# The residual sum of the fill on VectorE in one operation instead of on GpSimd in four passes

### What does this kernel compute?

```python
h = jnp.maximum(_layernorm(x, axis=-1), 0.0)
x = x + _L0_gnn_ref(h, adj, L0_gnn_W_fc, L0_gnn_W_attn)   # ends in elu(attn @ h)
h = jnp.maximum(_layernorm(x, axis=-1), 0.0)
x = x + _L1_gnn_ref(h, adj, ...)                          # three layers
...
for l in range(attn_w.shape[0]):      # in _L1_gnn_ref
    si = x @ attn_w[l, :d]
    sj = x @ attn_w[l, d:]
    scores = si[:, :, None] + sj[:, None, :] + attn_b[l]
    ...
    agg = jnp.einsum('bij,bjd->bid', attn, x)
    h = layernorm(x + agg, g1[l], beta1[l])
    ff = jax.nn.gelu(h @ W1[l] + b1[l], approximate=False) @ W2[l] + b2[l]
    x = layernorm(h + ff, g2[l], beta2[l])
```

### What does the change do?

In the fill (s < 0) the residual is added by VectorE in one operation over all four graphs, directly behind the elu sums and ahead of the dots for unit s + 3. GpSimd no longer adds it there. In the steps from 0 on nothing changes.

```diff
+                def early_residual():
+                    if v2 is not None:
+                        dve.wait_ge(elu_sum, st.nth0(v2))
+                        dve.wait_ge(xr_in, 16 * st.nth0(v2))
+                        dve.tensor_tensor(elu_r[:, :, :], elu_r[:, :, :], residual_x(v2)[:, :, :], ALU.add).then_inc(
+                            x1_ready, 1)
+
...
                     low_rows()
                     first_dots()
                     elu_sums()
+                    early_residual()
                     next_dots(range(T))
                     if sums_early:
                         mask_sums(v0)
...
                     made_root()
                     first_mask()
                     scaled_rows()
-                    residual_sum()
                     if -4 <= s <= -2:
                         low_halves(s + 4)
                     return
```

### What does the profiler show before the change?

How to read it: one execution, slowest core, us unless ns; L and a number is a source line. 1 busy time by engine, 2 the same in 40 slices (tenths; PEclk the granted TensorE clock), 3 DMA queues, 4 the chain that set the end, 5 groups by cost and what they waited for, 6 DMA issues and landing times.

```text
span 2790.3 us, 53432 instructions
## 1 busy us (share of the span) xinstructions
PE 2666.8 (96%) x16771; PEld 2393.1 (86%) x16868; DVE 2300.8 (82%) x8507; ACT 2147.7 (77%) x3982; POOL 1692.7 (61%) x2197
## 2 busy tenths in 40 slices
PE   3599999999999999999999999999999999999997
PEld 3488989898888898898888898989888998999997
DVE  6998888889888888888888888888988777777774
ACT  4588888878787878787878787878877776776774
POOL 5656655656766565666666665555666644544655
PEclk7699999999999999999999999999999999999999
DMA  6211122212222221212221212121223111111111
GB/s 206 89 65 50 65 76 65 71 61 86 84 95 69 67 73 52 80 65 82 80 96 60 80 65 77 57 79 50 97 80 99 54 52 52 35 52 52 50 63 53
DMA packets 118014, 201.34 MB, mean 72 GB/s; under 512 B 12736, under 2 KB 85472, under 8 KB 117728
## 3 DMA queue, kind: packets, MB, share of 16 engines
q1 hardware_dynamic: 117728, 197.87, 21.8%
HBM read 113.95 MB, written 83.89 MB: 71 GB/s over the span
## 4 chain that ended last, share of the span: by engine, by line
PE 70%; DVE 14%; POOL 7%; issue 5%; ACT 3%; DMA 0%; DVEq 0%; SPq 0%; POOLq 0%; ACTq 0%
PE bank L579 33%; PE bank L564 26%; PE ps_u L538 5%; DVE g_lo L927 3%; DVE st L901 3%; POOL xo L363 3%; PE ps_u L620 2%; PE ps_s L533 2%; POOL rs L1211 2%; POOL hb L363 2%; DVE ub L982 1%; DVE ub L1012 1%; PE ps_s L525 1%; DVE vb L896 1%; ACT g_hi L802 1%
## 5 line engine op out<-in xcount | busy, mean ns | idle before, releaser
L579 PE MATMUL bank<-w_hi,g_hi 128*128 128x256 f32 x3072 | 893.0, 291 | 18.9 <-DVE g_lo L927 18.2
L579 PE MATMUL bank<-w_hi,g_lo 128*128 128x256 f32 x3072 | 866.2, 282 | 0.0
L579 PE MATMUL bank<-w_lo,g_hi 128*128 128x256 f32 x3072 | 864.9, 282 | 0.0
L802 ACT ACTIVATE g_hi<-bank,b_eff 128x512 fp32r<-128x512 f32 x768 | 529.1, 689 | 433.1 <-PE bank L564 427.2
L927 DVE TENSOR_TENSOR g_lo<-bank,g_hi 128x512 fp32r<-128x512 f32 x768 | 517.5, 686 | 178.3 <-ACT bank L804 165.4
L564 PE MATMUL bank<-zt_hi,w_hi 128*128 128x512 f32 x1536 | 646.6, 421 | 6.9 <-DVE g_lo L927 3.6
L564 PE MATMUL bank<-zt_hi,w_lo 128*128 128x512 f32 x1536 | 607.1, 395 | 0.0
L564 PE MATMUL bank<-zt_lo,w_hi 128*128 128x512 f32 x1536 | 606.2, 395 | 0.0
L579 PEld LDWEIGHTS bank<-w_hi,g_hi 128*128 128x128 f32 x3072 | 579.9, 189 | 30.4 <-DVE g_lo L927 29.1
L579 PEld LDWEIGHTS bank<-w_lo,g_hi 128*128 128x128 f32 x3072 | 580.5, 189 | 0.8
L579 PEld LDWEIGHTS bank<-w_hi,g_lo 128*128 128x128 f32 x3072 | 579.6, 189 | 0.0
(11 more groups left out here) (96 smaller groups left out, 4251.4 us busy)
## 6 DMA issues: line engine op xcount, KB each, us to landing
xb<-x_scratch SPq DMA_DIRECT2D x88, 512.0 KB, 3.9
x_scratch<-xo SPq DMA_DIRECT2D x64, 512.0 KB, 4.7
xin<-in_x SPq DMA_DIRECT2D x38, 512.0 KB, 5.8
r_scratch<-elu_r SPq DMA_DIRECT2D x32, 512.0 KB, 3.0
xin<-r_scratch SPq DMA_DIRECT2D x32, 512.0 KB, 4.7
out<-xo SPq DMA_DIRECT2D x32, 512.0 KB, 3.3
m<-m_scratch SPq DMA_DIRECT2D x96, 128.0 KB, 3.8
x_scratch<-h SPq DMA_DIRECT2D x24, 512.0 KB, 2.9
```

What stands on the lines that cost most here:

```text
L579: mm = pe.matmul(y, g[:, c, r * P:(r + 1) * P], w[:, l, c, :], start=(c == 0 and n == 0), stop=(c == C - 1 and n == 2))
L802: act.activation(g_hi[:, c, :], block_in, ACT.Gelu, bias=bias).then_inc(g_hi_ready, 1)
```

### How fast was the old version?

| what | value |
|---|---|
| median of 3 runs | 2790.45 us (2789.67 to 2790.78) |
| profiled execution, its own time | 2792.42 us |
| its span | 2790.3 us |
| TensorE matmul busy | 2666.8 us, 96% |
| VectorE busy | 2300.8 us, 82% |
| ScalarE busy | 2147.7 us, 77% |
| GpSimd busy | 1692.7 us, 61% |

### Did it help?

The kernel needs nearly the same time, 0.17% less.

The changed kernel takes 2786.05 us (median of 22 runs, 2784.22 to 2787.59), the kernel before 2790.53 us (22 runs, 2788.47 to 2792.60). The ratio is 0.9983 with a 95% interval of 0.9977 to 0.9989, so the gain is 4.5 us. The profiled execution of the changed kernel took 2786.05 us, with a span of 2784.1 us.

A forecast was written before the change was run, and what follows sets the result against it. TensorE was taken to bound steady state, but the four fill steps to hang on transfers, short reductions and VectorE. Terms -2.2 + 0.8 + 0 - 1.0 = -2.4 us gave 2788.0 us, range 2784.5 to 2790.8.

The forecast's parts named there:

- Step -4: Fill step -4: load VectorE waits for lands some 4 us sooner, VectorE pays 1.15 us more; gain about 2.2 us.
- Step -3: Fill step -3: 1.15 us added, most contention stays, GpSimd's weight halves end about 2 us earlier; loss 0.8 us.
- Step -2: Fill step -2: 1.15 us added on VectorE's chain, but the row sums are freed; loss about none.
- Step -1: Fill step -1: four dots behind the elu sums save 0.5 us each against 1.15 us added; gain about 1 us.
- The rest of the kernel: Everything behind the four fill steps: starts earlier by their summed 2.4 us, passed on whole to the end.

### Why was the prediction right in direction and too small?

**The main cause.** The change makes the kernel 4.5 us faster (2790.53 to 2786.05 us, ratio 0.9983, 0.9977 to 0.9989). The traces show 4.8 us in the four fill steps before the first feed-forward. About 3.0 us come from step -4, in which GpSimd's four passes (5.11 us) held back two things the next norm needs: the load of group 3, queued behind the store of the summed rows, and GpSimd's own inverse root, queued behind its weight halves and mask. With the passes left on GpSimd and only these two moved ahead, 2.3 us of the 3.0 came; the other 0.7 us was not taken apart. The rest, 1.8 us, is contention: in steps -3 and -1 the passes slowed VectorE by more than the one operation costs that replaces them. The 3.0 us also hold some luck, as they are counted against one trace in which the load landed late; with other landings of the same load they would be 2.0 or 2.7 us, and the 2.3 us less by as much.

**Step -4, forecast 2.2 us, measured 3.0 us.** The prediction said that VectorE stood idle for a load that starts only after the passes, and that VectorE's own work would then be the limit. That held: with group 0's sum alone on VectorE the stretch shrank by 3.0 us and the others stayed. The term was mis-sized. The prediction had VectorE done with its biases (small operations on the scores) about 1.15 us later than the 50.3 us of before; the statistics behind them started at 50.55 us. VectorE's timeline, before and then after:

```profile
46.90 0.69 DVE L863 TENSOR_REDUCE small<-ps_s 128x4 f32<-128x512 f32 x1 [0.69 <-remote]
47.50 0.68 DVE L865 COPY small<-dots 128x4 f32<-128x4 f32 x1
```

```profile
44.50 3.41 DVE L848 SCALAR_TENSOR_TENSOR w_lo<-raw,g_col,w_hi 128x1024 fp32r<-128x1024 f32 x2
47.83 0.68 DVE L863 TENSOR_REDUCE small<-ps_s 128x4 f32<-128x512 f32 x1
48.43 0.15 DVE L865 COPY small<-dots 128x4 f32<-128x4 f32 x1
49.91 0.65 DVE L874 TENSOR_TENSOR cc<-small 128x4 f32<-128x4 f32 x1
```

Before, VectorE had waited for 0.7 us ahead of these biases, and the added operation fell in part into that gap. The biases themselves, with one of their small operations at 0.15 us and not 0.68 us, took 2.8 us where they had taken 3.4 us.

What the prediction did not see at all is GpSimd's order, in which it works off its instructions one behind the other. With the load issued ahead of the store and the passes left on GpSimd, the statistics came at 50.45 us but only 1.36 us reached the next step, since the root still stood behind passes, halves and mask until 55.41 us. With the roots put ahead of the mask as well, 2.3 us did. With the roots ahead alone, nothing came beyond a transfer that landed earlier. The changed kernel moves both at once. GpSimd's timeline, before and then after:

```profile
47.43 5.51 POOL L1218 TENSOR_TENSOR w_lo<-raw,w_hi 128x256 fp32r<-128x256 f32 x8
53.16 1.93 POOL L1257 TENSOR_SCALAR m_new<-m_new 128x512 bf16<-128x512 bf16 x1
55.82 1.04 POOL L1211 TENSOR_TENSOR rs<-ve,neg_half 128x4 f32<-128x4 f32 x1 [0.73 <-DVE ve L912]
```

```profile
42.66 8.56 POOL L1226 TENSOR_TENSOR w_lo<-raw,w_hi 128x256 fp32r<-128x256 f32 x8 [2.01 <-ACT w_hi L683]
51.44 1.93 POOL L1265 TENSOR_SCALAR m_new<-m_new 128x512 bf16<-128x512 bf16 x1
53.45 1.04 POOL L1219 TENSOR_TENSOR rs<-ve,neg_half 128x4 f32<-128x4 f32 x1
```

The halves start 4.8 us earlier and take 3 us longer, since VectorE's own halves and biases now run beside them. The root starts right behind the mask, without a bracket, 0.8 us after VectorE's variance was done; it ends at 54.49 us, as VectorE comes to the next step of the norm at 54.54 us. So both engines reach the norm together.

**Step -3, forecast a loss of 0.8 us, measured a gain of 1.05 us.** This is the step that failed. The prediction held that most contention stays, because the weight halves move into the dots and end only about 2 us earlier, which returns some 0.35 us of the 1.15 us added. The first half of that held. The dots did stay slow, and the added operation did delay what follows them: from the second elu sum to the mask sum behind the dots it was 8.26 us, 1.26 us more than before. But from there to the next statistics it was 6.24 us against 8.55 us, so 2.3 us were returned and not 0.35 us. VectorE's and GpSimd's timelines, before and then after:

```profile
65.07 0.69 DVE L1071 SCALAR_TENSOR_TENSOR elu_r<-ps_u,elu_r 128x512 f32<-128x512 f32 x1 [0.77 <-ACT ps_u L769]
72.07 1.20 DVE L942 TENSOR_TENSOR m_new<-adj_i,eye_i 128x512 bf16<-128x512 int32 x1
73.20 3.41 DVE L848 SCALAR_TENSOR_TENSOR w_lo<-raw,g_col,w_hi 128x1024 fp32r<-128x1024 f32 x2
77.13 0.77 DVE L867 TENSOR_SCALAR small<-dots,ab_col 128x4 f32<-128x4 f32 x1
80.62 1.40 DVE L901 BATCH_NORM_STATS2 st<-xin 128x6 f32<-128x256 f32 x4
```

```profile
61.97 0.69 DVE L1071 SCALAR_TENSOR_TENSOR elu_r<-ps_u,elu_r 128x512 f32<-128x512 f32 x1 [0.77 <-ACT ps_u L769]
70.23 1.20 DVE L942 TENSOR_TENSOR m_new<-adj_i,eye_i 128x512 bf16<-128x512 int32 x1
71.35 2.47 DVE L848 SCALAR_TENSOR_TENSOR w_lo<-raw,g_col,w_hi 128x1024 fp32r<-128x1024 f32 x2
72.75 2.86 POOL L1265 TENSOR_SCALAR m_new<-m_new 128x512 bf16<-128x512 bf16 x1
74.35 0.21 DVE L867 TENSOR_SCALAR small<-dots,ab_col 128x4 f32<-128x4 f32 x1
76.47 1.40 DVE L901 BATCH_NORM_STATS2 st<-xin 128x6 f32<-128x256 f32 x4
```

GpSimd's halves ended 8.92 us behind the second elu sum, not 12.80 us. Before, they ran beside all of VectorE's own halves and the first biases (to 77.87 us); now they ended at 70.89 us, ahead of them, and only GpSimd's mask ran beside VectorE's halves. The prediction had the part of this that comes from an earlier start: 2.1 us, forecast about 2. It left out that the halves themselves get shorter, 6.86 us and not 8.65 us, where VectorE runs dots beside them and not its own halves, and it priced too low what the earlier end gives back.

With only the sums of groups 1 to 3 moved, the same stretch gained 1.04 us. With four GpSimd additions that nobody waits for (idle passes) put in the old place of the four passes in the changed kernel it grew by 2.18 us and was then 1.13 us longer than before, about the added operation. So the gain is what the passes cost VectorE there, less that operation.

**Step -2, forecast about none, measured 0.1 us longer.** This held: the added operation and the contention relieved cancel. With four idle passes put back it grew by 1.3 us. With only groups 1 to 3 moved it was 0.35 us shorter than before, which stays unexplained.

**Step -1, forecast a gain of 1.0 us, measured 0.8 us.** The mechanism held: the dots behind the sums took 0.35 us from one to the next, where four of them had taken 0.86 us while the passes ran. The forecast's own terms, four times 0.5 us less 1.15 us, give 0.85 us, and it was rounded up. With the idle passes beside VectorE again, this stretch grew by 2.1 us.

**The rest of the kernel, forecast to pass the gain on whole.** It did within the scatter: 4.8 us in the fill, 4.5 us in the medians (3.1 to 6.4 us by the interval of the ratio). The forecast of 2788.0 us was 2 us too high. In the fill it was short by 2.4 us: 1.85 us for the sign of step -3 and 0.8 us for the size of step -4, less 0.2 us in step -1 and 0.1 us in step -2. The stated range of 2784.5 to 2790.8 us also holds the time before the change, so that the result fell into it says little about the mechanism; the stretches do.

The Trainium skill, "SBUF — State Buffer", section "Who interferes with whom", says that a VectorE instruction with two SBUF inputs contends with a GpSimd instruction that reads SBUF, and one with a single input outside the 2-port modes does not. The traces agree: a dot, two inputs, takes 0.42 us alone and 0.94 us beside GpSimd's halves, while four statistics, one input, take 1.40 us alone and 1.39 us beside them (at 50.45 us in the kernel with only the load issued ahead). By that rule the four passes, which read SBUF, collide with the dots, and taking them away frees the dots.

### What carries over to other kernels?

When an operation leaves an in-order engine, list everything that stands behind it there, not only who waits for its result: here the second chain (weight halves, mask, root) was invisible as long as the load came last, and moving either one alone gave 1.4 us or nothing where both gave 2.3 us. Where VectorE and GpSimd share a stretch, price GpSimd's passes at what they take from VectorE too (about 1.3 to 2.2 us for four 128x256 additions here), and a single VectorE operation of 1.2 us can be the cheaper one even on the engine that is the bottleneck. And measure a gain of a few microseconds in a kernel of 2.8 ms by stretches in the trace, since one dip of the granted clock cost 1.35 to 1.7 us here; take more than one trace where a stretch holds a transfer.

### What did the hardware show that was not expected?

- Eight weight halves of 128x256 on GpSimd took 5.51 us beside small VectorE operations, 6.86 us beside VectorE's dots, and 8.65 or 8.56 us where VectorE's own halves (128x1024) ran beside them for a part. Small VectorE operations of 128x4 elements took 0.65 us beside them and 0.16 us alone.
- The same 512 KB load of group 3, issued behind the same store, let the statistics start 12.64 us behind the elu sums in one trace, 12.29 and 11.64 us in two others, so a wait for a transfer is not a fixed size.
- The granted clock fell for a few microseconds in some executions and not in others. At the same 27 matmuls, about 150 us in, it fell in six of eight profiled executions (to 0.83 over 150 to 160 us in the kernel before, cost 1.35 us) and stayed at 1.00 in two. TensorE's two pauses just ahead were 1.42 and 0.91 us in the kernel before, where it fell, and 1.41 and 0.90 us in the kernel with four additional GpSimd passes, where it did not. In the kernel with only group 0 moved it fell to 0.91 over 1480 to 1500 us, with TensorE busy throughout and for 17.44 us of the 20 us before; that cost 1.7 us.
